# Sorted expert rows: scatter by token and choice inside the slot loop instead of gathering at the end

## The edit

The list of tokens is now built per choice (four blocks of 64 columns in one bank, from the same 32 products), with token numbers one higher so that zero means an empty place. From it VectorE makes two lists: `token` (an empty place gets a number out of bounds) and `home`, which is choice x 1024 + token, the row of the result in `choice_rows`. Gathers and scatters drop rows whose number is out of bounds. GpSimd issues 8 gathers, then in turn gather m and the scatter of slot tile m - 14; the sync engine's 64 stores and GpSimd's 32 gathers at the end are gone, and 8 plain loads on the sync engine read the rows back.

```diff
-    y_dram = nc.dram_tensor("slot_rows", [SLOTS * P, D], F32)
+    y_dram = nc.dram_tensor("choice_rows", [K * B * S, D], F32)
...
-        y_rows = y_dram.ap()
+        y_rows = y_dram.ap().rearrange("(k t p) d -> t p k d", k=K, p=P)
...
+        LATE = 14
...
-            with sp.Fori(0, SLOTS // 4) as n:
-                for j in range(4):
-
-                    sp.wait_ge(y_ready, 4 * n + (j + 1))
-                    sp.dma_start(y_rows[bass.ds(n * (4 * P) + j * P, P), :], y_sb[:, j, :]).then_inc(y_stored[j], 16)
+            for j in range(4):
+                sp.wait_ge(y_stored[j], 16 * SLOTS // 4)
+            for t in range(T):
+                sp.dma_start(yg[:, t * K:(t + 1) * K, :], y_rows[t]).then_inc(yg_in[t], 16)
...
-            for m in range(SLOTS):
+            def gather(m):
                 if m >= AHEAD:
                     pool.wait_ge(xt_done, m - AHEAD + 1)
                 pool.indirect_dma_start(
                     xg[:, m % AHEAD, :], None, x1_dram.ap(),
-                    bass.IndirectOffsetOnAxis(ap=token[:, m:m + 1], axis=0)).then_inc(gath[m % AHEAD], 16)
-
-            pool.wait_ge(slots_ready, 1)
-            for j in range(4):
-                pool.wait_ge(y_stored[j], 16 * SLOTS // 4)
-            for t in range(T):
-                for k in range(K):
-                    n = t * K + k
-                    pool.indirect_dma_start(
-                        yg[:, n, :], None, y_rows,
-                        bass.IndirectOffsetOnAxis(ap=slot_i[:, n:n + 1], axis=0)).then_inc(yg_in[t] if t < T - 1 else yg_last[k], 16)
+                    bass.IndirectOffsetOnAxis(ap=token[:, m:m + 1], axis=0),
+                    bounds_check=B * S - 1, oob_is_err=False).then_inc(gath[m % AHEAD], 16)
+
+            def scatter(m):
+                pool.wait_ge(y_ready, m + 1)
+                pool.indirect_dma_start(
+                    y_dram.ap(), bass.IndirectOffsetOnAxis(ap=home[:, m:m + 1], axis=0), y_sb[:, m % 4, :], None,
+                    bounds_check=K * B * S - 1, oob_is_err=False).then_inc(y_stored[m % 4], 16)
+
+            for m in range(AHEAD):
+                gather(m)
+            pool.wait_ge(home_ready, 1)
+            for m in range(AHEAD, SLOTS + LATE):
+                if m < SLOTS:
+                    gather(m)
+                if m >= LATE:
+                    scatter(m - LATE)
...
                 dve.wait_ge(list_done, 1)
-                dve.tensor_copy(token[:, :], bank[0][:, 0:SLOTS]).then_inc(token_ready, 1)
+                lists = bank[0][:, 0:K * SLOTS]
+                dve.tensor_scalar(kth[:, :, :], lists.rearrange("p (k s) -> p k s", k=K), 0.0, None, ALU.is_gt)
+                link(dve.tensor_reduce(listed, lists.rearrange("p (k s) -> p s k", k=K), AX, ALU.add))
+                link(dve.tensor_scalar(place, listed, 0.0, float(2 * K * B * S), ALU.is_equal, ALU.mult))
+                link(dve.scalar_tensor_tensor(out=listed, in0=listed, scalar=-1.0, in1=place, op0=ALU.add, op1=ALU.add))
+                dve.tensor_copy(token[:, :], listed).then_inc(token_ready, 1)
+                link(dve.tensor_tensor(kth[:, :, :], kth[:, :, :],
+                                       cst[:, C_KTH:C_KTH + K].unsqueeze(2).to_broadcast([P, K, SLOTS]), ALU.mult))
+                link(dve.tensor_reduce(place, kth[:, :, :].rearrange("p k s -> p s k"), AX, ALU.add))
+                dve.tensor_tensor(home[:, :], listed, place, ALU.add).then_inc(home_ready, 1)
...
-                if t == T - 1:
-                    dve.wait_ge(yg_last[k], 16)
-                elif k == 0:
-                    dve.wait_ge(yg_in[t], 16 * K)
+                if k == 0:
+                    dve.wait_ge(yg_in[t], 16)
```

More of the change, by code:

```diff
@@ L47 @@
 C_TRI = C_PID + 1
-NCONST = C_TRI + 2 * E
+C_KTH = C_TRI + 2 * E
+NCONST = C_KTH + K
 X_QK = 0
@@ L132, in attn_moe_program @@
         token = sb("token", [P, SLOTS], I32)
+        listed = posb[:, :, :].rearrange("p t e -> p (t e)")[:, 0:SLOTS]
+        kth = sel[:, :, :].rearrange("p t e -> p (t e)").rearrange("p (k s) -> p k s", k=K)
+        place = rc[:, :, :].rearrange("p t e -> p (t e)")[:, 0:SLOTS]
+        home = sb("home", [P, SLOTS], I32)
         ohr = ex_w[:, :, :].rearrange("p c n -> p (c n)")[:, 0:T * K * P // 2].bitcast(F16).rearrange("p (r n) -> p r n", n=T * K)
@@ L237, in attn_moe_program @@
         y_stored = [sem(f"y_stored{n}") for n in range(4)]
-        yg_in = [sem(f"yg_in{t}") for t in range(T - 1)]
-        yg_last = [sem(f"yg_last{k}") for k in range(K)]
+        yg_in = [sem(f"yg_in{t}") for t in range(T)]
+        home_ready = sem("home_ready")
         shared_ready = sem("shared_ready")
@@ L554, in token_list_mm @@
                         pe.wait_ge(idt_ready, n // K + 1)
-                    mm = pe.matmul(bank[0][:, 0:SLOTS], ohr[:, :, n], idt[:, :, n],
-                                   start=(n == 0), stop=(n == T * K - 1))
+                    at = n % K * SLOTS
+                    mm = pe.matmul(bank[0][:, at:at + SLOTS], ohr[:, :, n], idt[:, :, n],
+                                   start=(n == 0), stop=(n == T * K - 1), skip_group_check=True)
                 mm.then_inc(list_done, 1)
@@ L1252, in _constants @@
     c[:, C_MASK:C_MASK + S] = np.where(rel > 0, FAR, 0.0)
-    c[:, C_TOK:C_TOK + T] = np.arange(T)[None, :] * P + p
+    c[:, C_TOK:C_TOK + T] = np.arange(T)[None, :] * P + p + 1
     c[:, C_PID:C_PID + 1] = p
@@ L1257, in _constants @@
     c[:, C_TRI + E:C_TRI + 2 * E] = p <= e
+    c[:, C_KTH:C_KTH + K] = np.arange(K)[None, :] * B * S
     return c
```

## The program it belongs to

```python
scores = jnp.sqrt(jax.nn.softplus(flat @ router_w.T))          # flat: [1024, 256]
_, idx = jax.lax.top_k(scores + expert_bias, K)                # K = 4 of E = 32
topv = jnp.take_along_axis(scores, idx, axis=1)
topv = topv / (topv.sum(axis=-1, keepdims=True) + 1e-20)
# out[token] = sum over its 4 experts of share * swiglu_expert(flat[token])
out = out + _clamped_swiglu(flat, shared_gate_w, shared_up_w, shared_down_w)
x = _layernorm(x + out)
```

## Where the time went without the edit

| | |
|---|---|
| time, median of 3 runs | 284.53 us (282.24 to 286.51) |
| profiled execution, span from first to last instruction | 280.3 us (its own time is not listed apart) |
| VectorE busy | 205.8 us (73%) |
| TensorE busy | 187.8 us (67%) |
| ScalarE busy | 153.7 us (55%) |
| GpSimd busy | 98.7 us (35%), 102 instructions |
| mean granted clock of TensorE | 0.843 |

### One profiled run, no edit

One profiled execution on the slowest core, in us unless ns is written; L12 is line 12 of the kernel. 1 busy time (PEld: TensorE's weight loads), 2 busy tenths in 40 slices (PEclk: granted clock), 3 DMA queues, 4 the chain that ended last, 5 costly groups with the idle time before them and its releaser, 6 DMA issues.

```text
span 280.3 us, 5281 instructions
## 1 busy us (share of the span) xinstructions
PE 187.8 (67%) x1316; PEld 143.4 (51%) x1317; DVE 205.8 (73%) x625; ACT 153.7 (55%) x449; POOL 98.7 (35%) x102
## 2 busy tenths in 40 slices
PE   0599964999978353247998988989877979400000
PEld 0343422678966242235887977979656857200000
DVE  3888588398898788734987888879665849884663
ACT  2789665377574420404777878778555765331122
POOL 0000040000020000047777777657550007777760
PEclk9999995599998656556999999999999999855555
DMA  6946754435537400013567666677999332345341
GB/s 206 345 161 189 210 186 127 155 112 169 169 113 205 173 0 0 1 31 102 141 189 206 195 175 200 187 175 136 123 142 139 132 133 82 106 116 145 115 123 64
DMA packets 23359, 39.80 MB, mean 142 GB/s; under 512 B 3888, under 2 KB 15280, under 8 KB 23344
## 3 DMA queue, kind: packets, MB, share of 16 engines
q1 hardware_dynamic: 18736, 27.03, 29.6%
q0 software_dynamic: 4608, 12.59, 22.3%
HBM read 29.12 MB, written 10.49 MB: 141 GB/s over the span
## 4 chain that ended last, share of the span: by engine, by line
PE 38%; DMA 17%; DVE 17%; POOL 11%; ACT 7%; issue 7%; SPq 1%; POOLq 0%; ACTq 0%; DVEq 0%
PE bank L381 17%; POOL w_hi L358 10%; DMA slot_rows<-hT 8%; DMA w_in<-in_experts 6%; PE bank L451 5%; PE bank L495 4%; DVE w_lo L641 4%; PE bank L437 3%; PE bank L505 3%; PE bank L416 2%; PE bank L555 1%; ACT w_hi L1041 1%; DMA x_sb<-in_x 1%; DMA w_hi<-slot_rows,slot_i 1%; ACT hT L1053 1%
## 5 line engine op out<-in xcount | busy, mean ns | idle before, releaser
L348 POOL DMA_INDIRECT val<-x_rows,token x64 | 61.7, 964 | 67.7 <-DVE token L875 42.2
L381 PE MATMUL bank<-w_hi,hT 128*128 (+1 forms) x288 | 60.4, 277 | 1.1 <-DVE hT L879 0.8
L358 POOL DMA_INDIRECT w_hi<-slot_rows,slot_i x32 | 31.3, 978 | 30.9 <-DMA slot_rows<-hT 21.4
L1183 ACT ACTIVATE hT<-bank 128x256 f16<-128x256 f32 x72 | 27.5, 383 | 26.5 <-PE bank L495 25.8
L381 PE MATMUL bank<-w_lo,hT 128*128 (+1 forms) x144 | 39.8, 277 | 0.0
L641 DVE SCALAR_TENSOR_TENSOR w_lo<-w_in,w_hi 128x768 f16<-128x768 f32 x33 | 33.1, 1016 | 6.7 <-ACT w_hi L1041 6.5
L381 PE MATMUL bank<-w_hi,x_sb 128*128 (+1 forms) x144 | 35.1, 273 | 0.6 <-DVE locT L935 0.3
L879 DVE TENSOR_TENSOR hT<-bank,hT 128x256 f16<-128x256 f32 x72 | 30.2, 420 | 7.0 <-ACT hT L1183 6.9
L895 DVE TENSOR_TENSOR x_sb<-x_sb 128x128 f32<-128x128 f32 x72 | 21.3, 296 | 16.5 <-ACT x_sb L1187 13.7
L1041 ACT ACTIVATE w_hi<-w_in 128x768 f16<-128x768 f32 x33 | 27.6, 838 | 9.4 <-DMA w_in<-in_experts 9.3
L885 DVE TENSOR_SCALAR x_sb<-bank 128x256 f32<-128x256 f32 x72 | 29.9, 415 | 2.0 <-PE bank L381 1.5
(11 more groups left out here) (145 smaller groups left out, 369.2 us busy)
## 6 DMA issues: line engine op xcount, KB each, us to landing
w_in<-in_experts SPq DMA_DIRECT2D x33, 384.0 KB, 3.4
slot_rows<-hT SPq DMA_DIRECT2D x64, 128.0 KB
x_sb<-in_x SPq DMA_DIRECT2D x2, 512.0 KB, 4.5
x_rows<-z_sb SPq DMA_DIRECT2D x8, 128.0 KB, 3.2
val<-x_rows,token POOLq DMA_INDIRECT x64, 3.7
out<-p_sb SPq DMA_DIRECT2D x8, 128.0 KB, 2.6
cst<-in_consts SPq DMA_DIRECT2D x1, 740.5 KB, 7.9
ex_w<-in_expand SPq DMA_DIRECT2D x1, 576.0 KB, 4.8
```

The costliest lines, as they stand in the source:

```text
L348: pool.indirect_dma_start(xg[:, m % AHEAD, :], None, x1_dram.ap(), bass.IndirectOffsetOnAxis(ap=token[:, m:m + 1], axis=0)).then_inc(gath[ ...
L358: pool.indirect_dma_start(yg[:, n, :], None, y_rows, bass.IndirectOffsetOnAxis(ap=slot_i[:, n:n + 1], axis=0)).then_inc(yg_in[t] if t < T ...
L381: mm = pe.matmul(dst, lefts[c][a_], rights[c][b_], start=(c == 0 and a_ + b_ == 0), stop=(c == n - 1 and a_ == 1))
L1183: act.activation(xT[:, j % 4, 0:D], bank[(2, 7)[j % 2]][:, 0:D], ACT.Copy).then_inc(xth_ready, 1)
```

## Measured

Change in run time: +17.7%.

| | before | after |
|---|---|---|
| time, median | 284.3 us (282.24 to 286.51, 4 runs) | 333.44 us (332.29 to 336.48, 4 runs) |
| ratio to before | | 1.177, 95% interval 1.170 to 1.185 |
| span of the profiled execution | 280.3 us | 330.5 us |
| GpSimd busy | 98.7 us | 135.7 us |
| GpSimd's indirect DMAs | 96 | 128 |

The change makes the kernel 17.7% slower.

A forecast was written before the change was run, and what follows sets the result against it. GpSimd was to bound the kernel from first gather to last scatter: 124.2 plus 159 gives 283, landing 286, first load 290.5, then 21.8 and 4.9 give span 317; plus 4.2, 322 us, range 284 to 331.

The forecast's parts named there:

- GpSimd has slack before, none after, and sets the slot loop: Slot loop: GpSimd, with slack at 1.37 us per gather before, needs 2.5 us per slot after and becomes the bound.
- A dropped row makes an indirect DMA no cheaper: GpSimd's gathers and scatters: dropped rows save nothing, so each of the 128 operations is charged in full.
- 1.25 us per indirect DMA, from 0.95 us plus a gap of 0.3: First gather to last scatter on GpSimd: 127 x 1.25 = 159 us, from 124.2 to 283.
- The first add follows the last landing by 4.5 us, the time of one load: After the last scatter lands at 286, the first 512 KB load returns at 290.5 and the adds begin.
- Eight tiles of 2.73 us and 4.9 us for the last: Kernel's end: VectorE's adds for eight tiles take 21.8 us, then norm, copy and store of the last 4.9.
- 4.2 us from span to time: Whole kernel: 4.2 us, the difference between span and time before, added to the span of 317 us.
- The change removes stalls of 7 us and the 32 end gathers: Slot loop's end and last part: three stores of some 7 us, with gathers reading row 0, and 32 gathers go.
- The other side: GpSimd's work goes by live rows: 0.47 + 0.3 us per operation, 99 us for 128, time 262; faster by over 2%: 0.22.
- The two short terms: After the loop: last scatter landed at 286 us, and first load back 4.5 us later, at 290.5, when adds begin.

## Afterwards

### Why the kernel became slower, and why 322 us was too low

The main cause of the 17.7% is the number of indirect DMAs on GpSimd. In the changed kernel it starts one every 1.32 us, whether rows move or not, and the change gives it 128 of them in one in-order row, ahead of everything that ends the kernel. The loop needs 1.47 us per slot on TensorE; a gather and a scatter need 2.65 us on GpSimd. With all scatters turned into plain stores, through the same four buffers, the kernel took 270.2 us; with half of them 296.5; with all of them scattered 333.4. GpSimd's gaps in the changed kernel are all 0.30 to 0.31 us, so nothing held it up; the 74.6 us that ScalarE waits for landings are this rate, seen from behind the queue.

The Trainium skill, "DMA: Bandwidth & Descriptors", section "SWDGE vs HWDGE vs iDMA", says that for GpSimd's DMAs software on GpSimd's cores writes the descriptors, while those of the sync engine are made by hardware. The runs agree in effect: handing the writes to the sync engine, as plain stores in slot order, took the loop back to TensorE's pace.

Step by step:

- *GpSimd has slack before, none after, and sets the slot loop.* Right. Before, its gaps ended on TensorE 27 times in the loop, 14.6 us in all, some 6 us more than its bare gaps; in the changed kernel every gap is its bare one, and the loop's pace follows the operations on GpSimd: 2.65 us per slot with two of them, 1.98 with three per two slots, TensorE's 1.47 with one.
- *A dropped row makes an indirect DMA no cheaper.* Right. A scatter whose rows are all dropped took 1.03 us behind a gather, where those with live rows take 1.02, and gathers that drop rows take 1.026 us where the same gathers reading all rows took 0.978.
- *1.25 us per indirect DMA, from 0.95 us plus a gap of 0.3.* This is the larger term that was mis-sized, and with it the kernel came out slower than forecast. It is 1.32. The trace before already had one end gather start every 1.28 us, and the prediction took the typical 0.95 plus 0.3 instead. In the changed kernel the gather with its bounds check has a median of 1.026 us and the scatter 1.014. Of a gather's extra 0.08 us, 0.05 is the bounds check, as gathers without it took 0.978. The other 0.03 comes with the alternation: a gather right behind a scatter takes 1.03 us and one behind a gather 1.00, in the changed kernel and with half of the scatters turned into stores alike, and 0.98 against 0.95 without the check. Over 127 intervals, 0.07 us each are 9 us: the last scatter was put at 283 and started at 292.3. It landed 2.2 us later, not 3.
- *The first add follows the last landing by 4.5 us, the time of one load.* This is the step that was wrong in its mechanism. The load itself took 3.8 us (294.5 to 298.3), less than forecast. The first add came at 303.9, 9.3 us after the last landing, because VectorE still worked on the shared expert's tiles until 303.8. The sum put them at nothing; in the kernel before they ran while GpSimd gathered the result rows, and here they follow the last slots. That is 4.8 us more than forecast.
- *Eight tiles of 2.73 us and 4.9 us for the last.* The sum came out, 26.7 us forecast and 26.6 measured (303.9 to 330.5), with some luck: the eight took 2.83 us each and what follows the last one 4.0, two small errors that cancel.
- *4.2 us from span to time.* Too large, and it hid part of the miss. It set the span of one execution against the median of others. In each execution of the changed kernel the time is 1.8 to 1.9 us above the span, and the median is 2.9 above the profiled span.
- *The change removes stalls of 7 us and the 32 end gathers.* Both go, but the stalls were worth about 5 us together and not 7 each, as four slots take 5.85 us of each 7.66 us turn anyway. The kernel before with only the bounds check and the new lists added, its stores and end gathers kept, was 2.35% faster (0.9765, interval 0.970 to 0.983), with landings of gathers down from at most 7.9 us to 3.7; its trace accounts for 1 us of that. After the last write the changed kernel needs 36.0 us instead of 49.7. That gain of 13.7 us is paid for by writes that finish 63.9 us later.

The two short terms, 8.5 us at the last landing and 4.8 us after it, are the 13.3 us between the forecast span of 317 and the measured 330.5. The range ended at 331 us because the price of an operation was taken from plain gathers in a row, with no room for the check and the alternation that the diff adds, and because the shared expert's tiles were left out. The other side, work by live rows and 262 us, had a real chance in advance; a scatter that moves nothing at 1.03 us rules it out.

The Trainium skill, "Perfetto Trace Analysis", section "DMA Instruction — SWDGE (GPSIMD)", says that such an instruction's bar ends when its descriptors are made, not when data has moved. The trace agrees: the scatters of the changed kernel have bars of 1.01 us and land 2.3 us after issue (medians). Hence bars say what the queue of GpSimd costs, landings what a buffer costs.

### What to carry to other kernels

Count operations on an in-order engine per turn of the loop, busy time plus gap, and set the sum against the loop's pace: two at 1.32 us do not fit in 1.47. Then ask what ran in the shadow of the part that is taken away: here the shared expert's tiles came out of it and held up the first add. Work that is moved "into the shadow" of a loop must fit there, and skipping its content helps only if the engine is charged by content. A long wait on a ring of n buffers costs its turn's length less what n steps take anyway, not its own length.

### What the runs showed of the hardware that was not expected

- An indirect DMA on GpSimd has a cost that hardly depends on its rows: 0.94 to 1.03 us in the typical case, for a gather of 128 rows (0.946) or a scatter of none (0.98 to 1.03), plus 0.30 us to the next one.
- An indirect DMA right behind one of the other kind takes about 0.03 us longer: 1.03 us for a gather behind a scatter, 1.00 behind a gather. Why is not shown.
- A bounds check that drops rows costs about 0.05 us per gather (1.026 against 0.978 us with scatters between, 0.998 against 0.946 without) and does not pay itself back on GpSimd; it pays in the DMA engines.
- Gathers that all read one HBM row load the DMA engines more than their bytes would: in the stretch where whole tiles read row 0 the engines were 99% busy at 137 GB/s and stores took 7 us to land, while earlier in the same loop (142 to 160 us) they were 68% busy at 196 GB/s. With those reads dropped they were 28% busy at 88 GB/s. Reads of as many different rows were not tried beside it.
